# Heads in feature order, stacks by way of memory, quarter tiles between the heads

## What was changed

The tiles of 128 features are now made in the order of a list: query tile 0, key tile 0, the other query tiles, key tile 1, value tile 0 (values by features too), key tile 2, value tile 1 ahead of the heads, and key tile 3 and value tiles 2 and 3 in quarters, one quarter in each of twelve iterations of the heads' loop. Each query or key tile is staged in SBUF, saved to device memory as soon as it is there, and read back as stacks, with 2 transfers out and 4 in for each tile. The heads go in feature order, 0 to 15. All heads but one write one PSUM bank where two took turns. `y` is transposed by tiles of 128 features, three of them between late heads, and its projection begins with two feature tiles while the last heads run, in place of filler matmuls; ten filler matmuls stand behind it. The projection's weights, and those of keys and values, get buffers of their own. The low part of the first expert's weights is made in two halves.

```diff
+    if n == N_WP:
+        return 3
     return (n + 1) % 2 if n < N_EXP else EXPERT_BUFFERS[(n - N_EXP) % WBUFS]
+
+
+def weight_buffer(n):
+
+    return {N_WK: WBUFS + 2, N_WV: WBUFS + 3, N_WP: 1}.get(n, chunk_buffer(n))
...
-         + [("y", 0, 3), ("y", 1, 0), ("y", 2, 1), ("y", 3, 2)]
+         + [("y", c, 7 if c < DC - 1 else 3) for c in range(DC)]
          + [("xn", 0, 0), ("xn", 1, 1), ("xn", 2, 4), ("xn", 3, 5)])
+QKV_TILES = [(N_WQ, 0, 4), (N_WK, 0, 3), (N_WQ, 1, 5), (N_WQ, 2, 6), (N_WQ, 3, 7), (N_WK, 1, 4), (N_WV, 0, 5),
+             (N_WK, 2, 7), (N_WV, 1, 6), (N_WK, 3, 7), (N_WV, 2, 7), (N_WV, 3, 7)]
+TILE_AT = {(n, f): i for i, (n, f, _) in enumerate(QKV_TILES)}
+STACKED_TILES = [i for i, (n, _, _) in enumerate(QKV_TILES) if n != N_WV]
+
+
+STEP_AT = {0: (9, 0), 1: (9, 1), 2: (9, 2), 3: (9, 3), 4: (10, 0), 5: (10, 1), 6: (10, 2), 7: (10, 3), 9: (11, 0),
+           10: (11, 1), 11: (11, 2), 12: (11, 3)}
+TILE_BEHIND = {g: i for g, (i, c) in STEP_AT.items() if c == DC - 1}
+Y_TURN_AT = {8: 0, 13: 1, 14: 2}
+PROJ_BANK = [0, 1, 2, 4]
...
-        yT = [view(A, 2 * i, 2, F16, DC, NQ) for i in range(2)]
+        yT = [view(S, at, 2, F16, DC, NQ) for at in (40, 48)]
...
+        stage = [[view(S, 20 + k, 1, F16, 2, NQ)[:, i, :] for i in range(2)] for k in range(4)]
...
-            for n in (N_WK, N_WV, N_WP):
+            for n in (N_WK, N_WV):
                 load(n)
 
 
-            for s, (stack, done, parts) in enumerate(((q_stack, q_stacked, (0, 0, 1, 1)),
-                                                      (k_stack, k_stacked, (0, 1, 0, 1)))):
-                sp.wait_ge(qkv_lo, QT * (s + 1))
-                for j in range(P // HD):
-                    for g, part in enumerate(parts):
-                        sp.dma_start(stack[HD * g:HD * (g + 1), DC * j:DC * (j + 1), :],
-                                     qk[s][part][HD * j:HD * (j + 1), :, :]).then_inc(done[j], 16)
+            def save(i):
+
+                rows = stack_rows[STACKED_TILES.index(i)]
+                sp.wait_ge(qkv_hi, i + 1)
+                sp.dma_start(rows[0], qkv_slot(i)[0]).then_inc(tile_saved[i], 16)
+                sp.wait_ge(qkv_lo, i + 1)
+                sp.dma_start(rows[1], qkv_slot(i)[1]).then_inc(tile_saved[i], 16)
+
+            def stack(i):
+
+                n, f, _ = QKV_TILES[i]
+                rows, dst = stack_rows[STACKED_TILES.index(i)], q_stack if n == N_WQ else k_stack
+                sp.wait_ge(tile_saved[i], 32)
+                for g, part in enumerate(STACK_PARTS[n]):
+                    sp.dma_start(dst[HD * g:HD * (g + 1), P // HD * f:P // HD * (f + 1), :],
+                                 rows[part].rearrange("(j p) n -> p j n", p=HD)).then_inc(tile_stacked[i], 16)
+
+            save(TILE_AT[(N_WQ, 0)])
+            save(TILE_AT[(N_WK, 0)])
+            stack(TILE_AT[(N_WQ, 0)])
+            stack(TILE_AT[(N_WK, 0)])
+            for f in range(1, DC):
+                save(TILE_AT[(N_WQ, f)])
             load(N_EXP)
+            save(TILE_AT[(N_WK, 1)])
+            stack(TILE_AT[(N_WQ, 1)])
+            stack(TILE_AT[(N_WK, 1)])
             load(N_EXP + 1)
+            stack(TILE_AT[(N_WQ, 2)])
+            stack(TILE_AT[(N_WQ, 3)])
+            for f in range(2, DC):
+                save(TILE_AT[(N_WK, f)])
+                stack(TILE_AT[(N_WK, f)])
...
-            for s, n in enumerate((N_WQ, N_WK)):
-                for f in range(DC):
-                    qkv_high(n, f, qk[s][0][:, f, :])
-                if n == N_WQ:
-                    hi_part(N_WV)
+                    dst = value_rows(0, f)
+                else:
+                    dst = qkv_slot(i)[0]
+                    at = STACKED_TILES.index(i)
+                    if at >= 4:
+
+                        act.wait_ge(tile_saved[STACKED_TILES[at - 4]], 32)
+                nc.scalar.activation(dst, psum[:, bank, :], ACT.Copy, scale=QKV_SCALE[n]).then_inc(qkv_hi, 1)
+
+            qkv_high(0)
+            qkv_high(1)
+            qkv_high(2)
+            hi_part(N_WV)
+            qkv_high(3)
+            qkv_high(4)
             hi_part(N_WP)
-            for t in range(2):
-                qkv_high(N_WV, t, v_nat[0][:, :, t, :])
+            qkv_high(5)
+            qkv_high(6)
+            qkv_high(7)
 
...
+            qkv_high(8)
             for g in range(H - 1):
                 head_exponentials(g + 1)
-                if g == 1:
-                    qkv_high(N_WV, 3, v_nat[0][:, :, 3, :])
                 head_high(g)
+                if g in TILE_BEHIND:
+                    qkv_high(TILE_BEHIND[g])
+                if g in Y_TURN_AT:
+                    y_high(Y_TURN_AT[g])
             head_high(H - 1)
-
-
-            for t in range(3):
-                turn_hi("y", t, yT[0])
             hi_part(N_EXP)
-            turn_hi("y", 3, yT[0])
+            y_high(DC - 1)
...
             lo_part(N_WK)
+            qkv_low(0)
             slots_turned_low(3)
-
-            def qkv_low(s, t, dst, hi):
-                dve.wait_ge(qkv_hi, QT * s + t + 1)
-                src = psum[:, 4 + t % 4, :]
-                if s == 2:
-                    src = src.rearrange("p (h d) -> p h d", h=H)
-                nc.vector.scalar_tensor_tensor(dst, src, QKV_SCALE[N_WQ + s], hi, ALU.mult, ALU.subtract).then_inc(qkv_lo, 1)
-
-            for s, n in enumerate((N_WQ, N_WK)):
-                for f in range(DC):
-                    qkv_low(s, f, *(qk[s][i][:, f, :] for i in (1, 0)))
-                if n == N_WQ:
-                    lo_part(N_WV)
+            qkv_low(1)
+            qkv_low(2)
+            lo_part(N_WV)
+            qkv_low(3)
+            qkv_low(4)
             lo_part(N_WP)
-            for t in range(2):
-                qkv_low(2, t, *(v_nat[i][:, :, t, :] for i in (1, 0)))
+            qkv_low(5)
 
...
+                if g == 0:
+                    qkv_low(8)
+                if g - 1 in TILE_BEHIND:
+                    qkv_low(TILE_BEHIND[g - 1])
+                if g - 1 in Y_TURN_AT:
+                    y_low(Y_TURN_AT[g - 1])
...
-            for t in range(3):
-                turn_lo("y", t, yT)
-            lo_part(N_EXP)
+            lo_part(N_EXP, 0)
+            y_low(DC - 1)
             keep_projection(N_WP, 0)
-            turn_lo("y", 3, yT)
             keep_projection(N_WP, 1)
             center(0)
...
+            lo_part(N_EXP, 1)
...
+            def qkv_step(i, c):
+
+                n, f, bank = QKV_TILES[i]
+                hi_lo = w[weight_buffer(n)]
+                features = slice(f * P, (f + 1) * P)
+                if n == N_WV:
+                    for d in range(DC):
+                        last = product(psum[:, bank, c * P:(c + 1) * P], [x_[:, d, c * P:(c + 1) * P] for x_ in tT],
+                                       [x_[:, d, features] for x_ in hi_lo], d == 0, d == DC - 1)
+                else:
+                    last = product(psum[:, bank, :], [x_[:, c, features] for x_ in hi_lo], [x_[:, c, :] for x_ in tT],
+                                   c == 0, c == DC - 1)
+                if c == DC - 1:
+                    last.then_inc(products, 1)
+
+            def qkv_tile(i, bank_free):
+
+                pe.wait_ge(split_lo, splits(QKV_TILES[i][0]))
+                if bank_free:
+                    pe.wait_ge(qkv_lo, bank_free)
                 for c in range(DC):
-                    if n == N_WV:
-                        lhs, rhs = [x_[:, c, t * P:(t + 1) * P] for x_ in tT], [x_[:, c, :] for x_ in w[u]]
-                    else:
-                        lhs, rhs = [x_[:, c, t * P:(t + 1) * P] for x_ in w[u]], [x_[:, c, :] for x_ in tT]
-                    last = product(psum[:, 4 + t, :], lhs, rhs, c == 0, c == DC - 1)
-                last.then_inc(products, 1)
-
-            for t in range(QT):
-                keys_values(0, N_WK, t)
-            for t in range(2):
-                keys_values(1, N_WV, t)
+                    qkv_step(i, c)
+
+            def tile_step(i, c):
+
+                if c == 0:
+                    pe.wait_ge(qkv_lo, i if i > 9 else 8)
+                    if i == TILE_AT[(N_WV, DC - 1)]:
+                        wait_turned("y", 0)
+                qkv_step(i, c)
+
+            query_features(halves[1], 0)
+            qkv_tile(1, 0)
+            for f in range(1, DC):
+                query_features(halves[1], f)
+            qkv_tile(5, 1)
+            qkv_tile(6, 3)
+            qkv_tile(7, 5)
...
             pe.wait_ge(setup_done, 3)
+            wait_turned("hn", QT - 1)
             score_head(0)
-            keys_values(1, N_WV, 2)
-
-            pe.wait_ge(qkv_lo, 2 * QT + 2)
+            qkv_tile(8, 4)
+
+            pe.wait_ge(qkv_lo, 7)
             for g in range(H - 1):
                 score_head(g + 1)
                 turn_head(g)
-                if g == 0:
-                    keys_values(1, N_WV, 3)
                 if g >= 2:
                     head_out(g - 2)
+                if g in STEP_AT:
```

(142 more changed lines are left out.)

40 lines of the change are left out of this document (20 added, 20 removed).

## The computation

```python
x = x + xattn(layernorm(x), ctx)            # 512 rows, width 512, two batch entries

h = layernorm(x)
q, k, v = split(h @ W_attn)                 # 16 heads of 32 features each
att = softmax(causal(q @ k.T / sqrt(32)))   # 512 x 512 for each head
y = (att * decay) @ v                       # heads side by side: 512 x 512
x = x + y @ W_proj

x = x + soft_moe(layernorm(x))              # 8 experts, 256 slots each
```

## The kernel as it stood

| | before |
|---|---|
| time, median of 3 runs | 800.78 us (799.85 to 941.27) |
| the profiled execution's own time | 800.78 us |
| its span, slowest of 8 cores | 799.0 us (the cores: 796.4 to 799.0) |
| busy over the span: PE, DVE, ACT, POOL | 97%, 76%, 57%, 27% |
| chain that ended last, by engine | PE 87%, DVE 5%, ACT 3%, issue 2%, SPq 1%, DMA 1% |
| granted TensorE clock, mean of a core | 0.996 to 1.0 |

### One profiled run, no edit

How to read it: one execution, slowest core, us unless ns; L and a number is a source line. 1 busy time by engine, 2 the same in 40 slices (tenths; PEclk the granted TensorE clock), 3 DMA queues, 4 the chain that set the end, 5 groups by cost and what they waited for, 6 DMA issues and landing times.

```text
span 799.0 us, 13659 instructions; the slowest of 8 cores (796.4 to 799.0 us)
## 1 busy us (share of the span) xinstructions
PE 777.6 (97%) x5722; PEld 494.8 (62%) x5722; DVE 608.0 (76%) x702; ACT 452.9 (57%) x629; POOL 219.4 (27%) x114
## 2 busy tenths in 40 slices
PE   8999999999999999999988999999999999999997
PEld 5544444464444444457466656555688988988896
DVE  5977877788888989968589888676676865785662
ACT  3212211228565887645479747555787776686673
POOL 0000000001999999930057602321900000000000
PEclk9999999999999999999989999999999999999999
DMA  6723343130566356433830002001636367447610
GB/s 183 228 105 106 110 154 105 53 106 1 178 217 204 113 179 195 153 86 119 192 113 2 2 2 80 0 1 53 211 107 190 120 219 262 128 157 246 208 58 14
DMA packets 18781, 99.08 MB, mean 124 GB/s; under 512 B 2336, under 2 KB 2848, under 8 KB 8480
## 3 DMA queue, kind: packets, MB, share of 16 engines
q1 hardware_dynamic: 18720, 98.22, 38.4%
HBM read 93.75 MB, written 0.26 MB: 118 GB/s over the span
## 4 chain that ended last, share of the span: by engine, by line
PE 87%; DVE 5%; ACT 3%; issue 2%; SPq 1%; DMA 1%; DVEq 0%; ACTq 0%
PE psum L1470 27%; PE psum L1472 27%; PE psum L1471 27%; ACT A L747 2%; SPq L518 1%; PE psum L1698 1%; DMA raw<-in_ctx_stream 1%; PE psum L1887 1%; DVE A L1194 1%; PE psum L1773 1%; PE psum L1485 1%; PE psum L1500 1%; PE psum L1683 0%; ACT whi L605 0%; DVE S L962 0%
## 5 line engine op out<-in xcount | busy, mean ns | idle before, releaser
L605 ACT ACTIVATE whi<-raw 128x2048 f16<-128x2048 f32 x50 | 95.3, 1907 | 176.5 <-PE psum L1472 143.7
L930 DVE SCALAR_TENSOR_TENSOR wlo<-raw,whi 128x2048 f16<-128x2048 f32 (+1 forms) x50 | 119.4, 2388 | 46.0 <-ACT whi L605 46.0
L560 POOL TENSOR_TENSOR run_sum<-run_sum,S 128x512 f32<-128x512 f32 x61 | 136.4, 2236 | 5.8
L1470 PE MATMUL psum<-A,whi 128*128 128x512 f16 (+1 forms) x304 | 108.4, 357 | 2.8 <-DVE A L962 2.4
L1471 PE MATMUL psum<-A,whi 128*128 128x512 f16 (+1 forms) x304 | 108.4, 357 | 0.0
L1472 PE MATMUL psum<-A,wlo 128*128 128x512 f16 (+1 forms) x304 | 108.4, 357 | 0.0
L1470 PE MATMUL psum<-whi,A 128*128 128x512 f16 x256 | 97.0, 379 | 0.7 <-DVE A L962 0.7
L1472 PE MATMUL psum<-whi,A 128*128 128x512 f16 x256 | 97.0, 379 | 0.0
L1471 PE MATMUL psum<-wlo,A 128*128 128x512 f16 x256 | 97.0, 379 | 0.0
L1470 PE MATMUL psum<-S,whi 128*128 128x256 f16 (+1 forms) x304 | 84.6, 278 | 0.3 <-DVE S L962 0.3
L1470 PE MATMUL psum<-S,A 128*128 128x256 f16 (+1 forms) x416 | 83.6, 236 | 1.1 <-issue 1.1
(11 more groups left out here) (198 smaller groups left out, 1626.5 us busy)
## 6 DMA issues: line engine op xcount, KB each, us to landing
raw<-in_ctx_stream SPq DMA_DIRECT2D x29, 1024.0 KB, 6.9
raw<-in_first_stream SPq DMA_DIRECT2D x16, 1024.0 KB, 11.9
A<-in_first_stream SPq DMA_DIRECT2D x16, 1024.0 KB, 15.9
S<-in_second_stream SPq DMA_DIRECT2D x8, 1024.0 KB, 6.7
raw<-in_square_stream SPq DMA_DIRECT2D x5, 1024.0 KB, 6.0
S<-in_slot_embeds SPq DMA_DIRECT2D x4, 1024.0 KB, 9.8
S<-in_slot_turned SPq DMA_DIRECT2D x4, 1024.0 KB, 9.8
S<-A SPq DMA_DIRECT2D x32, 128.0 KB, 2.3
```

What stands on the lines that cost most here:

```text
L560: nc.gpsimd.tensor_tensor(run_sum[:, :], other, S[:, tile, :], ALU.add).then_inc(sum_kept, 1)
L605: nc.scalar.activation(flat(w[u][0]), raw[u], ACT.Copy, scale=1.0 if n == N_WQ else UP).then_inc(ahead_hi if n in AHEAD else split_hi, 1)
L930: last = nc.vector.scalar_tensor_tensor(flat(w[u][1])[:, cols], raw[u][:, cols], UP, flat(w[u][0])[:, cols], ALU.mult, ALU.subtract)
L1470: nc.tensor.matmul(out_, lhs[0], rhs[0], start=start, stop=False)
```

## Forecast, written ahead of the run

It took handovers rather than TensorE to bound the second block. Gains of 10 us at the start and 3.5 behind the heads, less 6.5 for parts and 0.5 for quarters, gave 6.5 us: 794 us, range 787 to 803.

## Timing with the edit

Run time went down by 0.97%.

| | before | after |
|---|---|---|
| time, median | 800.61 us (4 runs) | 792.65 us (4 runs) |
| ratio to the kernel before | | 0.9903, 95% interval 0.9881 to 0.9926 |
| span of the slowest core, all cores | 799.0 us, 796.4 to 799.0 | 790.9 us, 788.9 to 790.9 |
| busy over the span: PE, DVE, ACT, POOL | 97%, 76%, 57%, 27% | 98%, 77%, 57%, 28% |

The kernel is 1.0% faster, 8.0 us by the medians. One run on each side (941.27 us before, 820.20 us after) was a slow one, and the ratio leaves both out. Four landmarks on VectorE divide the gain; each is the mean over the 8 cores of the profiled execution, in us from the start of the span. The gain column is after minus before for each stretch.

What follows compares the result with a forecast made beforehand.

Steps and rivals of the forecast that it cites:

- up to the third head: Second block, ahead of the heads: first decay at 391 and third head at 400, so about 10 us gained.
- parts and quarters from the third head to the last: Between heads: added high and low parts lose 6.5 us, and quarters of tiles on TensorE are charged 0.5 us.
- last decay to the first projected row: Behind the heads: three transposes with their parts and half of a 2.3 us weight part leave the path, some 3.5 us.
- from there to the third block: VectorE chain up to 483.5: stays as it is, so the gain is kept.
- the heads would start earlier: Ahead of the heads: stacks at about 384, TensorE on other tiles until about 389, first decay at 391; about 10 us gained.
- what it called a wait: Ahead of the heads: tiles done at 386, stacks landing only at 400.8, first decay at 400.9; this wait goes.
- each pair of high and low parts between the heads: Six pairs between heads: each low part waits for ScalarE and delays the decay by about 1.1 us; 6.5 us lost.
- the quarters of tiles would hide in TensorE's gaps: Between heads: 12 steps of 0.65 us, 0.4 us free per head on TensorE; most hides ahead of the exponentials, 0.5 us charged.
- the transposes of y and half of a weight part would leave the path behind the heads: Behind the heads, from 459.7 to 466.5: three transposes with parts and half a weight part leave the path, some 3.5 us.
- the chain up to the third block stays as it is: VectorE chain up to 483.5: unchanged, with what follows bound by TensorE, so the gain is kept.
- The way to the other side: Strongest counter-case: quarters not hidden, 8 us more, and the round trip through memory 3 us longer; time about 804 us.

## Looking back

### Why the prediction was right

The forecast was 794 us, and 792.65 were measured. The main cause of the gain is that the heads start 8.1 us earlier, the first decay (VectorE's first work behind a head's transposes) at 391.7 instead of 399.8 us (means of 8 cores). Before, the first group of heads needed all eight query and key tiles for its stacks, eleven of the twelve tiles stood ahead of the first decay, and that decay also waited for the last of all 32 stack transfers, since it writes over the buffer from which they read. After, the first group's stacks need only two tiles and eight transfers, issued from 376 us on, nine tiles stand ahead of the first decay, and the tiles lie in a buffer that the decay doesn't touch.

Both the early stacks and the few tiles are needed. With the last three tiles made whole ahead of the heads the first decay came at 399.6 us (kernel 797.94 us), and with the first stacks filled only after seven tiles it came at 401.0 us (kernel 801.91 us). How the 8.1 us divide is an estimate: two tiles fewer are 24 matmuls of 0.22 us, 5.2 us; VectorE's wait for the last stacks was 2.2 us; and TensorE's idle time from 370 us to the first decay fell from 0.7 to 0.1 us. No run leaves out that wait alone.

| step of the prediction | forecast | measured (means of 8 cores) |
|---|---|---|
| up to the third head | -10 | -9.3 |
| parts and quarters from the third head to the last | +7.0 | +4.8 |
| last decay to the first projected row | -3.5 | -4.3 |
| from there to the third block | 0 | +0.8 |
| sum | -6.5 | -8.0 |

- That the heads would start earlier, and that TensorE's tiles and no longer the stacks would set their start, was right, to 0.7 us in the sum. The forecast had the stacks at 384, where its own terms add up to 384.8, and TensorE free at 389; on the slowest core the stacks landed at 384.9 and the scores of the second head start at 388.9. But what it called a wait was for the most part TensorE's own work, two tiles that moved in between the heads; the stacks that landed at 400.8 were the last ones, while the first head's had let TensorE begin its scores at 391.8. And the 10 us are 8.1 at the first decay and 1.2 in the second gap between heads, which lost the value tile that lay in it. The forecast had all 10 at the first decay: it set 391 for the slowest core's 400.9, and it took the second part of the third head's decay, at 409.9, for its start, which was at 408.8. With the trip through memory left out, and the same number of transfers, the first decay came at 391.3 and the time, 791.70 us, could not be told from the changed kernel's: the trip's own length is not on the path.
- That each pair of high and low parts between the heads costs more than VectorE's 0.69 us was right, but 1.1 us was too much. The wait for ScalarE in front of the low part was 0.23 us in five of the six, not 0.4. The pairs add 0.78 us each to the heads, on a core where nothing else waits; the gap behind one is 0.15 us shorter where it has no pair itself. This is the term that was mis-sized: 4.8 us in all where 6.5 + 0.5 were charged.
- That the quarters of tiles would hide in TensorE's gaps was right, and the 0.5 us charged for them were not there. The gaps between heads without a pair are 3.31 to 3.54 us with and without them, though TensorE went from 8.7 to 9.8 us busy in 10.
- That the transposes of y and half of a weight part would leave the path behind the heads was right, 4.3 us for 3.5. With y put back behind the heads the kernel took 798.45 us, 5.8 us more, though some of that comes from its order by features, which lets no row be projected before all four tiles are turned, and about 1.7 us on three of the cores from a clock that fell. So the run shows that the overlap pays, and not how much.
- That the chain up to the third block stays as it is was wrong. The other half of the weight part, 1.14 us, was not removed but moved onto the same chain, just in front of the first row maximum. The gain at the first projected row is 8.8 us and 8.0 us at the third block. The price was to be seen in the diff, as a second call behind the tokens' parts.
- The way to the other side, quarters that are not hidden and a round trip that takes longer, did not come about, but for one core: there the last stacks of heads 4 to 7 landed at 401.0 us, and the scores of head 4 came 1.5 us late. With a 1 MB weight load issued behind these stacks instead of ahead of them they landed by 396.2 us on every core and no gap was long; the kernel took 791.90 us, a difference too small to call.

So the mechanism of the start was right only in part. The four terms missed by 0.7, 2.2, 0.8 and 0.8 us, not all in the same direction, and the sum by 1.5 us.

The detour through memory belongs to the new order of heads. Its reason is in the Trainium skill, "DMA: Bandwidth & Descriptors", section "Rules for kernel authors": an access pattern on the SBUF side in which a dimension other than the first steps whole partitions lands in the wrong bytes, and the regrouping should be done by separate transfers or on the DRAM side. Here four heads lie on 128 rows of one tile and have to come to lie on the same 32, so from SBUF each would need transfers of its own, while from memory one transfer takes all four; no run here tried the wrong form. It does not make the transfers fewer in all: the kernel before has 32, the changed one 16 saves and 32 stack transfers. What falls is what the first head waits for: all 32 before its decay then, and now four saves and eight stack transfers.

### What to carry to other kernels

- When a stage waits for a reshuffle by transfers, look for the smallest group of consumers that could start and give it its own inputs first; then check what else stands ahead of it, since the start moves only when both the transfers and the compute ahead are short. Here the first decay was back at 400 to 401 us with either one taken away.
- Look also at what the first consumer writes. Here its output lay over the buffer that the transfers read, so it waited for all of them, and VectorE stood idle for 2.2 us on average.
- An engine with some tenths free per round can take small pieces of work at no cost (here 12 quarters of 0.65 us); an engine that is full takes the full price of each piece (here 0.78 us for a 0.69 us instruction). Decide by the fullest engine of the round, not by the one that does the products.
- Work that is moved off one part of a serial chain is only gained if it doesn't come back further down the same chain.

### What the runs showed of the hardware that was not expected

- TensorE's granted clock fell behind stretches in which it was partly idle, and not on every core that had one. With y behind the heads, TensorE was 3.0 to 3.4 of 5 us busy on cores 0, 3 and 6, and in the next 5 us the clock was 1.00, 0.67 and 0.66; a 512 column matmul then started every 0.43 us instead of 0.22, which is the 1.2 GHz level against 2.4. With the first stacks late, a stretch of 10 us with under 2 us of matmuls went with a clock of 0.55 in its second half and 0.77 in the 5 us of full work behind it. The Trainium skill, "TensorE: Matmul & The Clock Gate", section "Part 1: The HAM clock gate", says that the throttled state is the default and that activity releases it. The traces agree in these stretches: the clock fell behind idle time, and in the 5 us behind those named it was back at 1.00, with TensorE 5.0 and 4.2 us busy.
- The time from the issue of a 128 KB stack transfer to its landing is no fixed number: 2.3 us from SBUF to SBUF in the kernel before, 4.1 us at the median from memory in the changed one, and 1.9 to 9.7 us for saves and stacks ahead of the heads, where the queues also carried a 1 MB load.
- Matmuls of all 8 cores ran at the full granted clock (means of 0.999 to 1.0 in the changed kernel), 0.22 us for 512 columns.
